# Loads of w_down's quantized tiles move from GpSimd's to SyncE's queue, with six side steps per chunk instead of two

## The edit

Each w_down tile that is to be quantized is loaded by SyncE's queue, with semaphores of its own, where GpSimd's queue loaded it; the store of the finished tile stays on GpSimd. After each chunk of stage A up to six steps of the list are taken instead of two.

```diff
     def emit_one_down_tile(i, h_rdy_d):
         b = i % 2
-        W("gpsimd", d_free[b])
-        state["dq"][b] = DMA("gpsimd", f"qd{b}", wstd[b][:],
+        W("sync", d_free[b])
+        state["dq"][b] = DMA("sync", f"s2g{b}", wstd[b][:],
                              wd_in[128 * i:128 * (i + 1), :])
-        W("vector", (f"qd{b}", state["dq"][b]), d_tq[b], h_rdy_d)
+        W("vector", (f"s2g{b}", state["dq"][b]), d_tq[b], h_rdy_d)
...
                                    scalar=nsg, in1=sil_t[i][:],
                                    op0=ALU.mult, op1=ALU.mult))
-                for _ in range(2):
+                for _ in range(6):
                     if steps:
                         steps.pop(0)()
```

## The program it belongs to

```python
state = _apply_butterfly(u @ W_b_rank @ W_b_state, A_factors)
x = layernorm(x + state @ W_c_rank @ W_c_model + D_vec * u)

def ternary_quant(w):
    scale = jnp.mean(jnp.abs(w)) + 1e-8
    return jnp.clip(jnp.round(w / scale), -1.0, 1.0) * scale

up, gate = x @ quant(W_up).T, x @ quant(W_gate).T      # 8192 x 2048 each
x = layernorm(x + (silu(up) * gate) @ quant(W_down).T) # 2048 x 8192
```

## The kernel as it stood

| | |
|---|---|
| time, median of 2 runs | 3188.89 us (3184.58 to 3193.19) |
| profiled execution: time, span of the slowest core | 3200.01 us, 3198.5 us |
| granted TensorE clock, mean over the span | 0.770 |
| TensorE matmuls busy | 1515.3 us (47%) |
| VectorE busy | 1548.8 us (48%) |
| chain that ended last: waits for w_down's loads into wstd | 16% of the span |
| 32 matmuls of one projection in a chunk, at full clock | 6.91 us |

### One profiled run, no edit

The page is one execution under the profiler, slowest core; times in us unless marked ns, Lnnn a source line. Parts: engine busy times, 40 slices in busy tenths (PEclk is TensorE's granted clock), DMA queues, the critical chain, the costliest instruction groups (busy, mean ns, idle before and its releaser), DMA issues.

```text
span 3198.5 us, 19074 instructions; the slowest of 8 cores (3164.0 to 3198.5 us)
## 1 busy us (share of the span) xinstructions
PE 1515.3 (47%) x6530; PEld 663.8 (21%) x6530; DVE 1548.8 (48%) x1316; ACT 75.6 (2%) x69; POOL 241.0 (8%) x457
## 2 busy tenths in 40 slices
PE   0500000001301931048857947947947947969860
PEld 0200000001200410013323413413413413424330
DVE  1366777774643132374364374265265365191234
ACT  0000000000000000000000000000000000000000
POOL 0000000000011000010011011011011011010000
PEclk9955555555555965579979989989979979999995
DMA  6599999993099034354354254255255254070002
GB/s 209 121 315 330 338 333 328 329 330 107 0 215 140 18 133 158 138 185 131 99 176 146 99 177 145 89 170 162 99 164 158 99 164 145 1 218 7 14 27 105
DMA packets 200938, 505.59 MB, mean 158 GB/s; under 512 B 49082, under 2 KB 114764, under 8 KB 174156
## 3 DMA queue, kind: packets, MB, share of 16 engines
q0 software_dynamic: 66704, 302.28, 29.5%
q1 hardware_dynamic: 87676, 109.82, 11.3%
q10 hardware_dynamic: 46464, 92.28, 9.9%
HBM read 445.87 MB, written 50.33 MB: 155 GB/s over the span
## 4 chain that ended last, share of the span: by engine, by line
DMA 31%; PE 25%; DVE 24%; issue 14%; ACTq 4%; POOL 1%; DVEq 1%; ACT 0%; POOLq 0%; SPq 0%
DMA wstd<-w_down 16%; PE ps_a L516 9%; PE ps_a L528 9%; DMA wst<-w_up 6%; DVE terd_t L486 4%; PE ps_a L578 4%; ACTq L78 3%; DVE wgT L467 3%; DMA wstd2x<-w_down 3%; DVE terd_t L482 3%; DVE wgT L463 3%; DVE wupT L463 3%; DMA ucst<-u 2%; DVE acc_g L317 2%; DVE acc_u L302 1%
## 5 line engine op out<-in xcount | busy, mean ns | idle before, releaser
L578 PE MATMUL ps_a<-hid,wdn 128*128 128x512 bf16 x2048 | 498.1, 400 | 575.1 <-DVE yac L592 194.9
L516 PE MATMUL ps_a<-s_fm,wupT 128*128 128x512 bf16 x2048 | 476.5, 393 | 244.6 <-DMA s_fm<-s_scr 173.9
L528 PE MATMUL ps_a<-s_fm,wgT 128*128 128x512 bf16 x2048 | 452.5, 379 | 0.0
L578 PEld LDWEIGHTS ps_a<-hid,wdn 128*128 128x128 bf16 x2048 | 200.6, 102 | 868.6 <-issue 675.8
L359 PE MATMUL ps_t<-ident_s,z_tmp 128*128 128x128 f32 x128 | 31.0, 421 | 663.1 <-DVE z_tmp L351 663.1
L547 DVE SCALAR_TENSOR_TENSOR hid<-ps_a,hc,sil 128x1024 bf16<-128x1024 f32 x64 | 82.0, 1282 | 542.2 <-PE ps_a L528 542.2
L516 PEld LDWEIGHTS ps_a<-s_fm,wupT 128*128 128x128 bf16 x2048 | 205.2, 101 | 507.6 <-issue 283.3
L482 DVE TENSOR_SCALAR terd_t<-wstd,hc 128x2048 bf16<-128x2048 f32 x64 | 82.3, 1286 | 458.1 <-DMA wstd<-w_down 458.1
L528 PEld LDWEIGHTS ps_a<-s_fm,wgT 128*128 128x128 bf16 x2048 | 200.5, 98 | 241.6
L302 DVE TENSOR_REDUCE acc_u<-wst 128x1 f32<-128x1024 f32 x128 | 154.0, 1213 | 88.5 <-DMA wst<-w_up 88.5
L467 DVE SCALAR_TENSOR_TENSOR wgT<-wst,hc,wgT 128x1024 bf16<-128x1024 f32 x128 | 164.4, 1285 | 13.3
(11 more groups left out here) (74 smaller groups left out, 540.0 us busy)
## 6 DMA issues: line engine op xcount, KB each, us to landing
wst<-w_up SPq DMA_DIRECT2D x128, 512.0 KB, 11.4
wst<-w_up POOLq DMA_DIRECT2D x128, 512.0 KB, 4.7
wst<-w_gate POOLq DMA_DIRECT2D x128, 512.0 KB, 5.4
wstd<-w_down POOLq DMA_DIRECT2D x64, 1024.0 KB, 6.5
wstd<-w_gate POOLq DMA_DIRECT2D x43, 1024.0 KB, 10.7
wstd<-w_down ACTq DMA_DIRECT2D x43, 1024.0 KB, 10.0
scr_d_scr<-terd_t POOLq DMA_DIRECT2D x64, 512.0 KB, 3.0
wdn<-scr_d_scr SPq DMA_DIRECT2D x64, 512.0 KB, 6.0
```

What stands on the lines that cost most here:

```text
L516: fn = lambda e, p_=pa, cc=c, h=hh, s_=s, ci_=ci: e.matmul(p_[:, 512 * h:512 * (h + 1)], wupT[:, 8192 * (s_ % 2) + SUPE * cc + 128 * ci_: ...
L528: fn = lambda e, p_=pg, cc=c, h=hh, s_=s, ci_=ci: e.matmul(p_[:, 512 * h:512 * (h + 1)], wgT[:, 8192 * (s_ % 2) + SUPE * cc + 128 * ci_: 8 ...
L578: fn = lambda e, p_=pd, kk=k, h=hh, d_=db, j_=c % 2, hb=b % 2: e.matmul(p_[:, 512 * h:512 * (h + 1)], wdn[d_][:, 256 * kk + 128 * j_:256 * ...
```

## Timing with the edit

Faster: a run takes 8.1% less time than it did.

The changed kernel took 2942.64 us (median of 11 runs, 2923.43 to 3116.14); the kernel before took 3195.12 us beside it. The ratio is 0.9186, with a 95% interval from 0.9156 to 0.9215. The medians contain a few disturbed executions, which the ratio leaves out.

What follows compares the result with a forecast made beforehand. The prediction took serial ternary w_down tiles, loaded and stored through one in-order GpSimd queue, to bound the kernel. Block 0's 150 us and 165 us over blocks 1 to 5, about 315 off 3188.9 us, gave 2870 us, range 2810 to 2930.

Steps and rivals of the forecast that it cites:

- the gain set down for each of blocks 1 to 5: Blocks 1 to 5: 32 us of wait and about 6 us of slow restart go, about 5 us lost: 33 us each.
- the loss at one chunk of matmuls that waits behind six tiles in a row: Stage A, blocks 1 to 5: chunk 4 waits for a PSUM evacuation queued behind six tiles, about 5 us lost.
- a slow restart of TensorE: Blocks 1 to 5, after the wait: 32 matmuls take 9.83 us instead of 7.07; about 6 us a block go away.
- Block 0: Block 0: 140 us from faster tiles and 28 us from an earlier start, less some 18 us: 150 us saved.
- The main cause: Ternary w_down tiles: load, store waiting for quantizing, next load in one GpSimd queue give an 11.42 us pitch.
- the forecast 132 us (24 at 5.5 us): Block 0: 24 tiles at 5.5 instead of 11.4 us save 140 us.
- the two chunks (28 us): Block 0: six steps a chunk let the scale of w_down start two chunks earlier, saving 28 us.
- 18 us had been set down as lost: Block 0: the last chunks' matmuls now wait behind tiles, costing some 18 us.
- a tile every 5.3 to 5.5 us: w_down tiles, two buffers, loads on SyncE: a buffer's cycle is 6.36 + 3.7 + about 0.6 us.
- 32 us of wait removed: Blocks 1 to 5: tiles left over after stage A hold TensorE about 32 us each; that wait goes away.
- the forecast's own remark that VectorE bounds stage B: Stage B: bound by VectorE and stays; two tiles prefetched in it add little.
- The rival way out: SyncE loads don't overlap, tiles keep 11.4 us, evacuations blocked 69 us: about 3250 us; slower by over 2%: chance 0.02.

## Looking back

### Why the prediction was right in direction and too low in time

The forecast was 2870 us, with 2810 to 2930 as its range; the kernel took 2942.64 us, and by the ratio, 0.9186, 260 us were saved (8.1% of 3195.12) where 315 were forecast.

The step that failed is the gain set down for each of blocks 1 to 5, the blocks that quantize 8 tiles of w_down beside their matmuls: 33 us were forecast and 24.3 measured, which is 43 us over the five, most of what is missing. In it the loss at one chunk of matmuls that waits behind six tiles in a row was set at 5 us and measured 10.6, and a slow restart of TensorE was set at 6 us where 2.4 came back. Block 0, which makes 24 tiles, came out as forecast.

**The main cause was named rightly.** The kernel is faster because a load of w_down no longer stands, in one queue in order, behind a store that waits for the quantizing of the tile before. With the loads moved and two steps a chunk kept, the ratio to the kernel before was 0.9062 (0.9034 to 0.9089); with six steps and the loads left where they were, it was 1.0157 (1.0096 to 1.0219). So the loads bring all of the gain. It is their place in the order that does it, and not the queue: with the loads still on GpSimd's queue, but issued one tile ahead of the store, the kernel took 2949.68 us, ratio 0.9219 (0.9153 to 0.9284), the same as on SyncE within its interval. The Trainium skill says, on the page "DMA: Bandwidth & Descriptors", section "Issuing engines are not separate DMA queues", that transfers of all issuing engines run on the same 16 DMA engines, so that a second engine saves only the time to issue them. These runs agree as long as no load stands behind a wait: 0.9219 on GpSimd's queue and 0.9186 on SyncE's. In the kernel before one does, and there the move to SyncE alone was worth some 300 us (0.9062), where GpSimd had spent 0.53 us on the issue of each of 64 loads, 34 us in all.

**Block 0 came out right, through errors that cancel.** 150 us were forecast, 149.7 were measured. The 24 tiles took 152.5 us instead of the forecast 132 (24 at 5.5 us), since each took about 6.4 us with the evacuations among them; they had taken 272.9 us, so 120 us were saved and not 140. Against that the first tile began 50.7 us after the start of stage A (the matmuls with the up and gate weights), where it had begun after 86.6 us: 35.9 us earlier, and not only the two chunks (28 us) forecast. The six steps bring this: with six steps and the loads left on GpSimd's queue it began after 51.1 us. And what follows the last tile grew by 6.5 us, where 18 us had been set down as lost. That the three add up to the forecast is luck.

**A price that was wrong, but cancelled: a tile every 5.3 to 5.5 us, from 6.36 us a load.** The load's time was taken from a kernel with one load in flight, and one store issued 0.53 us ahead of it. With two loads in flight, a load took 8.2 us (median) and a store 8.0 us instead of 3.0, and VectorE waited 134.8 us for stores to leave its output buffers, a wait that the forecast did not have. That the size of the loads matters was shown by halving them: stores of unchanged size then landed after 5.5 us, and the kernel took 2875.09 us. In block 0 the price cost the 20 us told above; in blocks 1 to 5 it cost next to nothing, since six tiles in a row took 33.7 us on average where 33 were forecast. These two stretches of 12 us during tiles show the traffic; the first is of the kernel before, the second of the changed one (window, its length, busy us of each engine, granted clock, DMA share, GB/s):

```profile
1294.00:1306.00 12.00, 0.00 (x0) 0.00 (x0) 3.64 (x2) 0.00 (x0) 1.64 (x4) 0.50 0.37 131
```

```profile
1366.00:1378.00 12.00, 12.00 (x58) 5.40 (x57) 6.39 (x4) 1.11 (x1) 1.30 (x2) 1.00 0.79 262
```

The rate doubles, from 131 to 262 GB/s, and the DMA engines go from 37% to 79% busy (over all of block 0's tiles, from 139 to 238 GB/s and from 40% to 73%); the transfers do not keep the times that they had one at a time. More buffers alone hardly help: with a third output buffer the tile blocks became only 14 us shorter in sum (289.9 against 296.9 us in block 0; 6.6 us in blocks 1 to 5 together), and VectorE then waited 110.1 us for loads.

**The step that failed: 33 us for each of blocks 1 to 5.** The forecast had 32 us of wait removed, 6 us of slow restart removed, and 5 us lost at chunk 4 of stage A (the fifth of eight); measured were 24.3 us a block (121.7 us for five). The wait ahead of stage B (the matmuls with w_down) did go (156.7 us over five blocks before, 8.6 us after). The loss at chunk 4 was 10.6 us and not 5 (stage A takes 125.6 us, and 115.0 us with two steps a chunk). The forecast had set 33 us of tiles against two chunks of 27.6 us. VectorE's timeline in block 1 shows what else stands there, an evacuation ahead of the tiles and one behind them:

```profile
1360.63 1.28 DVE L547 SCALAR_TENSOR_TENSOR hid<-ps_a,hc,sil 128x1024 bf16<-128x1024 f32 x1 [12.53 <-PE ps_a L528]
1361.83 1.28 DVE L482 TENSOR_SCALAR terd_t<-wstd,hc 128x2048 bf16<-128x2048 f32 x1
...
1395.39 2.35 DVE L486 SCALAR_TENSOR_TENSOR terd_t<-wstd,hc,terd_t 128x2048 bf16<-128x2048 f32 x1
1397.66 1.28 DVE L547 SCALAR_TENSOR_TENSOR hid<-ps_a,hc,sil 128x1024 bf16<-128x1024 f32 x1
```

With 33.7 us of tiles on average, the two evacuations of 2.6 us together, and 27.6 us for the two chunks, 8.7 us are left, and that is what chunk 4 waited on average (43.7 us over five, 11.0 at most). Then TensorE came back slow, 9.45 us for its first 32 matmuls in block 1 instead of 7.07, 1.9 us more on average of the five. And of the 6 us of slow restart ahead of stage B little came back: the two lines that the forecast took it from differ by 2.8 us (9.83 and 7.07), and stage B went only from 93.8 to 91.4 us. VectorE is busy for 81.6 us of it in block 1, with the change as before it, which agrees with the forecast's own remark that VectorE bounds stage B. That six steps are the reason for the loss at chunk 4 is shown by the run with two steps: no such wait, and stage A took 115.0 instead of 125.6 us. This part of the change was forecast as a help; over the whole it costs about 1.4% (0.9186 over 0.9062), since its 15.8 us in block 0 (296.9 against 312.7 us) are less than five times 10.6 us.

**The rest.** Stage A of block 0 began 6.3 us later than before (1032.88 against 1026.56 us), ahead of all tiles. That is less than the spread of the eight cores in one execution of the changed kernel, which began it between 1013.87 and 1037.51 us; what moves it was not tried. Behind block 5 another 2.7 us were lost.

**The rival way out, about 3250 us if loads on SyncE did not overlap, did not come.** But its mechanism is real: in the run with six steps and serial loads, chunk 4 waited 37.42 us in block 1, stage A of blocks 1 to 5 took 163.5 us instead of 147.6, and the profiled core's span was 3253.3 us.

### What to carry to other kernels

A queue in order passes a wait on: look for a load that stands behind a store which waits for compute, and issue the load first or elsewhere; which queue it is hardly mattered here. When transfers begin to overlap, cost them with the time that they take together, not with the median of a kernel in which they ran one at a time. When work stands ahead of a wait, count all that stands there, the evacuations and the slow restart too: here they were 4.5 us of a loss of 10.6. And side work on an engine that also frees PSUM should come in portions that fit behind one chunk of matmuls (two tiles did, six did not; numbers between were not tried), even if a larger portion empties the list sooner.

### What the runs showed of the hardware that was not expected

The landing time of a store of 512 KB (median) was 3.0 us in the kernel before, 8.0 us in the changed one beside loads of 1 MB each, 5.5 us beside loads of 512 KB, and 3.8 us with the loads of 1 MB on the same queue, one tile ahead, where the loads took 7.7 us. Who is issued first goes with it: when a tile is finished, its store and the load into the buffer that it frees go out half a microsecond apart. In the kernel before and with the loads on GpSimd one tile ahead the store goes first (at 1305.14 and the load at 1305.67 us; at 1102.82 and 1103.34 us), in the changed kernel the load (at 1087.44 and the store at 1087.94 us). That this order is the reason was not tried by itself. The case with 3.8 us moved the lateness from the store to the load, and the kernel's time was the same; so a late store alone does not say that stores are the limit.

After a wait of 11.0 us TensorE needed 9.45 us for 32 matmuls, after one of 1.72 us 7.07 us. The granted clock, the third number from the end in these lines of the changed kernel, was 0.60 in that wait and 0.74 over the matmuls behind it, and 1.00 (2.4 GHz) in the second case:

```profile
1388.10:1399.00 10.90, 0.00 (x0) 0.00 (x0) 8.38 (x5) 0.00 (x0) 1.31 (x2) 0.60 0.58 188
1399.08:1408.40 9.32, 9.32 (x33) 3.72 (x34) 6.33 (x4) 0.00 (x0) 0.93 (x1) 0.74 1.04 373
...
2322.84:2329.70 6.86, 6.86 (x32) 3.03 (x32) 2.97 (x3) 0.00 (x0) 0.00 (x0) 1.00 0.01 2
```
